# Recurrence output in four chunks of 256 tokens, three of them finished inside the mixing rounds

## Chip, cores and metric

The kernel runs on the eight cores of one Trainium2 chip, with no exchange between them: each core takes one window of 1,024 tokens of one of four sequences and writes 512 of them. The time is device microseconds of the slowest core. Three runs of the kernel before gave 599.68 to 601.06 us, median 600.3.

## What is computed

Four layers follow one another, each with a residual sum and a layer norm (written `_layernorm`, epsilon 1e-5) behind it. The change touches the end of the second and the beginning and end of the third and fourth.

```python
x = L0_attn_hidden_states                                   # 4 x 1024 x 128
x = _layernorm(x + _L0_attn_ref(x, Wq, Wk, Wv, Wo))         # attention with a Taylor feature map
x = _layernorm(x + _L0_ffn_ref(x, wf, uf, bf, wi, ...))     # recurrence over the 4 sequences
x = _layernorm(x + _L1_attn_ref(x, ln1_w, tm_mix_k, ...))   # 4 layers of time and channel mixing
x = _layernorm(x + _L1_ffn_ref(x, W1, b1, phases, ...))     # feed-forward with sines

# _L0_ffn_ref: c over the 4 sequences, then the output
def step(c, xt):
    ft = sigmoid(xt @ wf.T + c @ uf.T + bf)
    it = sigmoid(xt @ wi.T + c @ ui.T + bi)
    gt = tanh(xt @ wc.T + c @ uc.T + bc)
    return ft * c + it * gt
h = tanh(x @ wo.T + c_final @ uo.T + bo)

# _L1_ffn_ref
imag = w_imag * sin(theta + hidden * 0.1)
quantum_phase = cos(theta) * w_real + sin(theta) * w_imag
out = relu(hidden + quantum_phase * imag * 0.1) @ W2 + b2
```

## The kernel before

Three functions each hold one block of five instruction streams, one for each engine, written out by hand; a block begins on an engine when all engines have ended the one before. `attention` takes the first 346 us. `recurrence` (346 to 406 us) steps over the four sequences, called b, each of 1,024 tokens in two halves of 512 (a). `mixing_and_feed_forward` takes the rest.

In `recurrence`, TensorE computes for each b and half the gate products from x (`gates_from_x`, L800) and from the state (`gates_from_state`, L807), ScalarE the three gates (L871), and VectorE the next state (`next_state`, L907 to L913). Between them stand the last attention output, its layer norm (`normalise_rows`, L126, with the power on GpSimd, L120), and the turn of its rows (`turn_x1`, L147, copied on ScalarE at L153). `take_own` (L140) picks this core's own sequence on VectorE into `stream`, `turn_own` (L814) transposes it on TensorE and ScalarE copies it (L881). For the last b, TensorE runs the gate products from x for both halves, those from the state for half 0, `turn_own`, those for half 1, then a bias row (L825) and the own rows (L827) for both halves, then the state's part (L833). ScalarE applies Tanh to each half (L887) and afterwards computes two small sines (L729, L731, with a table load) and `decay` (L735, with another). VectorE adds the residual (L941), computes the statistics (L103, L110, L113), and normalises all eight tiles (L126) into `x2`. Meanwhile GpSimd folds vectors into the mixing weights (L996, nine products, the last of 2,048 columns).

In `mixing_and_feed_forward`, 16 rounds (4 layers of 4 chunks of 256 tokens) are pipelined by slots: in slot s each engine runs, in one fixed order, steps of round s (`tm_statistics`), s-1 (aggregate, epsilon, power, normalise, turn, keys, running maximum L1616, GpSimd's three subtractions L1842, L1847, L1852), s-2 (exponentials, scans, `divide` L1653), s-3 and s-4. The feed-forward part (`ff`) follows from slot 19 on for two chunks; its sines (L1473) and `add_wave` (L1748) are in slots 21 and 22. VectorE's order in a slot ends with `add_logs`, `add_wave`, `add_channel_mix`, `running_maximum`, `divide`, `cap_cr`, `tm_statistics`; GpSimd's with `old_argument`, `new_argument`, `lead_argument`. `phase_coefficient` (L1532 to L1537) stands on VectorE ahead of slot 16. Chunk s of `x2` is first read by `tm_statistics(s)` at the end of slot s, and again by `tm_normalise` and `add_time_mix`.

Of the kernel before, what the change touches and what calls it, by code (L numbers as in the profile page):

```python
# [6 lines left out]
ALU = mybir.AluOpType  # L7
# [3 lines left out]
P = 128  # L11
NB, T = 4, 1024
# [29 lines left out]
MOMENT_STEPS = 3  # L42


def recurrence_constants(nc, keep, sb):
# [8 lines left out]
    for n in ("w_in", "own_done", "att_out", "att_added", "moments_done", "rstd_done", "x1_done", "x1_turned", "x1_T_done"):  # L54
        keep["rec"][n] = sem(n)
# [669 lines left out]
def phase_waves_and_decay(nc, act, mix, ff):  # L725
# [5 lines left out]
    nc.scalar.activation(cosine[:, :], cosine[:, :], ACT.Sin, scale=SIN_SCALE).then_inc(ff["phase_waves"], 1)  # L731

# [5 lines left out]
def recurrence(nc, io, keep):  # L738
# [5 lines left out]
    with ExitStack() as ctx:  # L744
# [14 lines left out]
        hidden, summed = sb("hidden", [P, NT, C]), sb("summed", [P, NT, C])  # L759
# [4 lines left out]
        misc_tok = misc[:, :].rearrange("p (n c) -> p n c", c=C)  # L764
        gate_ps = [ps(f"gate_ps_{n}") for n in GATES]

# [6 lines left out]
        out_ready, hidden_done, sum_done = sem("out_ready"), sem("hidden_done"), sem("sum_done")  # L773
# [19 lines left out]
        def _(pe):  # L793
# [29 lines left out]
            def output_from_own(a):  # L823

                nc.tensor.matmul(misc_tok[:, half_tiles[a], :], ones_row[:, :], out_bias[:, None, :].to_broadcast([1, HT, C]), start=True, stop=False)  # L825
                for n in range(a * HT, (a + 1) * HT):
                    nc.tensor.matmul(misc[:, cols(n)], own_T[:, cols(n)], w_out[:, :], start=False, stop=False)  # L827

            def output_from_state(a):

                pe.wait_ge(state_done, state_count(NB, a))
                for n in range(a * HT, (a + 1) * HT):
                    mm = nc.tensor.matmul(misc[:, cols(n)], state[:, cols(n)], u_out[:, :], start=False, stop=(n == (a + 1) * HT - 1))  # L833
                mm.then_inc(out_ready, 1)
# [6 lines left out]
            for b in range(1, NB):  # L841
                gates_from_state(b, 0)
                if b == 1:
                    pe.wait_ge(first_bias_done, 1)
                    pe.wait_ge(last_done, QUARTERS)
                    attention_out(nc, keep, LAST, misc)
                elif b == LAST:
                    turn_own()
                gates_from_state(b, 1)
                if b == 2:  # L850
                    turn_x1(nc, pe, keep, LAST, misc)
                if b + 1 < NB:
                    for a in range(HALVES):
                        gates_from_x(b + 1, a)
            pe.wait_ge(own_T_done, 1)
            pe.wait_ge(const, 1)
            for a in range(HALVES):
                output_from_own(a)
            for a in range(HALVES):
                output_from_state(a)  # L860

        @block.scalar
        def _(act):
# [13 lines left out]
            for b in range(NB):  # L877
                gates(b, 0)
                if b == LAST:
                    act.wait_ge(own_turned, 1)  # L880
                    nc.scalar.copy(own_T[:, :], misc[:, :]).then_inc(own_T_done, 1)  # L881
                gates(b, 1)
                if b == 2:
                    copy_x1_T(nc, act, keep, LAST, misc)
            for a in range(HALVES):
                act.wait_ge(out_ready, a + 1)
                nc.scalar.activation(hidden[:, half_tiles[a], :], misc_tok[:, half_tiles[a], :], ACT.Tanh).then_inc(hidden_done, 1)  # L887
            phase_waves_and_decay(nc, act, keep["mix"], keep["ff"])

        @block.vector  # L890
        def _(dve):
# [53 lines left out]
            for a in range(HALVES):  # L945
                normalise_rows(nc, dve, rec, NB + a, summed, x2, half_tiles[a])
# [1055 lines left out]
```

## Time and profile before

| | |
|---|---|
| median of three runs | 600.3 us |
| profiled execution | 599.56 us |
| its longest span (core 3) | 597.7 us |
| its shortest span (core 5) | 583.2 us |
| VectorE, ScalarE, TensorE busy on core 3 | 65%, 75%, 87% |

Read the spans of the cores first, since the slowest one is the time, and then the timeline of the stage in question: a share of busy time is a mean over stages with different limits. A row of the timeline gives the start, the duration, engine, line, operation, tiles and count, and in brackets how long the engine was idle before it and what ended that.

### The profile page before, as it was taken

What the parts mean: (1) busy time and instruction counts of PE and PEld (TensorE: products, weight loads), DVE (VectorE), ACT (ScalarE), POOL (GpSimd) and SP (SyncE); (2) the same over time, 40 slices, a digit from 0 to 9 for tenths busy, and PEclk for the clock granted to TensorE, in tenths of its full rate; (3) what the DMA queues carried; (4) which work ended last, traced back from release to release, by engine and by line L of the source; (5) the groups of instructions that cost most, each with busy time, mean ns of one, the idle gap of its engine ahead of it and who ended that gap; (6) DMA issues with size and microseconds to landing.
All of it is one profiled execution on the core that took longest, in us unless ns stands there. A gap on an engine that the chain in (4) does not pass through costs nothing. (4 is left out here: it accounts for less than half of the span.)

```text
span 597.7 us, 10526 instructions; the slowest of 8 cores (583.2 to 597.7 us)
## 1 busy us (share of the span) xinstructions
PE 522.1 (87%) x3496; PEld 281.0 (47%) x3496; DVE 391.4 (65%) x985; ACT 449.1 (75%) x743; POOL 138.4 (23%) x175
## 2 busy tenths in 40 slices
PE   2956999999999999999999999974799899895865
PEld 1622333333343333343334334442678788774654
DVE  1511444455768546775466659975799999988466
ACT  1444999999989999989999932452589888884545
POOL 8000000000001000010000101923566566555234
PEclk9957999999999999999999989985799999997679
DMA  7899987758776788778771146000000000000000
GB/s 181 213 138 235 197 177 158 150 125 184 167 161 135 127 174 188 166 98 179 115 156 26 20 99 196 2 0 1 1 1 2 1 2 2 2 2 0 0 2 18
DMA packets 22263, 56.75 MB, mean 95 GB/s; under 512 B 6209, under 2 KB 8642, under 8 KB 21954
## 3 DMA queue, kind: packets, MB, share of 16 engines
q1 hardware_dynamic: 22178, 56.03, 45.5%
q8 instruction: 28, 0.46, 0.4%
q14 instruction: 25, 0.20, 0.2%
q10 hardware_dynamic: 32, 0.07, 0.1%
HBM read 34.84 MB, written 17.04 MB: 87 GB/s over the span
## 5 line engine op out<-in xcount | busy, mean ns | idle before, releaser
L511 ACT ACTIVATE att_probs<-att_slot 128x1024 f32<-128x1024 f32 (+2 forms) x320 | 269.2, 997 | 22.3 <-PE att_slot L419 16.0
L619 DVE SCALAR_TENSOR_TENSOR att_probs<-att_probs,att_causal 128x256 f32<-128x256 f32 x192 | 96.3, 512 | 109.7 <-ACT att_probs L511 108.3
L449 PE MATMUL att_sums<-att_probs,att_v_strips 128*32 128x512 f32 (+3 forms) x1536 | 158.8, 502 | 0.9 <-issue 0.6
L419 PE MATMUL att_slot<-att_q_rows,att_k_rows 49*128 49x512 f32 (+3 forms) x768 | 130.7, 409 | 15.3 <-DMA att_k_rows<-parts 7.9
L419 PEld LDWEIGHTS att_slot<-att_q_rows,att_k_rows 49*128 49x128 f32 x768 | 63.6, 189 | 140.4 <-ACT att_probs L511 108.4
L120 POOL TENSOR_TENSOR rec_rstd<-rec_var_eps,rec_neg_half 128x8 f32<-128x8 f32 (+1 forms) x6 | 9.9, 1644 | 362.5 <-DVE rec_var_eps L113 362.5
L449 PEld LDWEIGHTS att_sums<-att_probs,att_v_strips 128*32 128x32 f32 x1536 | 33.8, 108 | 50.5 <-issue 42.3
L496 ACT ACTIVATE att_hi<-att_slot 128x1024 fp32r<-128x1024 f32 x16 | 16.4, 1025 | 26.3 <-PE att_slot L375 17.3
L1285 PE MATMUL mix_ring<-mix_c_xk,mix_from_ck 128*128 128x256 f32 x112 | 29.7, 411 | 6.6 <-DVE mix_c_xk L1594 6.6
L532 DVE SCALAR_TENSOR_TENSOR att_lo<-att_slot,att_hi 128x1024 fp32r<-128x1024 f32 x16 | 19.6, 1225 | 19.7 <-ACT att_hi L496 19.7
L593 DVE TENSOR_TENSOR y_strips<-att_sums,att_before 128x512 f32<-128x512 f32 x32 | 22.0, 686 | 11.2 <-PE att_sums L449 11.2
L1302 PE MATMUL mix_ring<-mix_from_cv,mix_relu 128*128 128x128 f32 x224 | 27.5, 276 | 1.8 <-ACT mix_relu L1445 1.4
L1302 PEld LDWEIGHTS mix_ring<-mix_from_cv,mix_relu 128*128 128x128 f32 x224 | 27.0, 192 | 3.4 <-ACT mix_relu L1445 2.8
L375 PE MATMUL att_slot<-den,att_wq 128*128 128x512 f32 x32 | 18.4, 702 | 10.6 <-DMA att_wk<-in_wkT 10.5
L1285 PEld LDWEIGHTS mix_ring<-mix_c_xk,mix_from_ck 128*128 128x128 f32 x112 | 21.2, 199 | 11.9 <-DVE mix_c_xk L1594 9.4
L1441 ACT ACTIVATE mix_relu<-mix_ring 128x256 f32<-128x256 f32 x56 | 19.8, 378 | 4.2 <-PE mix_ring L1285 4.1
L611 DVE RECIPROCAL att_weight<-den 128x128 f32<-128x128 f32 x24 | 22.7, 945 | 0.0
L1445 ACT ACTIVATE mix_relu<-mix_relu 128x256 f32<-128x256 f32 x56 | 21.8, 419 | 0.4
L1560 DVE TENSOR_SCALAR mix_cm_xn<-stream,mix_cm_moments,mix_cm_rstd 128x128 f32<-128x128 f32 x30 | 18.5, 655 | 1.9 <-POOL mix_cm_rstd L1830 1.1
L871 ACT ACTIVATE rec_gate_forget<-rec_gate_ps_forget,rec_gate_bias 128x512 f32<-128x512 f32 x6 | 4.1, 688 | 20.4 <-PE rec_gate_ps_forget L807 20.4
L1842 POOL TENSOR_TENSOR mix_e_old<-mix_top 128x256 f32<-128x256 f32 x16 | 11.1, 694 | 35.2 <-DVE mix_top L1616 35.2
L1248 PE MATMUL mix_ring<-mix_from_identity,mix_tm_xn 128*128 128x128 f32 x32 | 6.5, 286 | 13.4 <-DVE mix_tm_xn L1560 13.4
(238 smaller groups left out, 861.3 us busy)
## 6 DMA issues: line engine op xcount, KB each, us to landing
att_q_rows<-parts SPq DMA_DIRECT2D x96, 128.0 KB, 4.1
att_k_rows<-parts SPq DMA_DIRECT2D x96, 128.0 KB, 6.7
parts<-att_hi SPq DMA_DIRECT2D x16, 512.0 KB, 3.3
parts<-att_lo SPq DMA_DIRECT2D x16, 512.0 KB, 4.0
den<-in_xT SPq DMA_DIRECT2D x4, 512.0 KB, 9.9
rec_x_in_tok<-in_x SPq DMA_DIRECT2D x4, 512.0 KB, 5.9
num<-y_strips SPq DMA_DIRECT2D x63, 32.0 KB
den<-y_strips SPq DMA_DIRECT2D x63, 32.0 KB
```

Of the source, the lines that this page charges most:

```text
L419: mm = nc.tensor.matmul(slot[:, to:to + queries.stop - queries.start], k_rows[gi % 2][rows, h, keys], q_rows[gi % 2][rows, h, queries], st ...
L449: mm = nc.tensor.matmul(sums[STRIP * h:STRIP * h + STRIP, from_:to], v_strips[:, j, HPG * gi + h, :], probs[i % RING][:, h, from_ - lo_:to ...
L511: nc.scalar.activation(probs_of(m), scores_of(g, m), ACT.Square).then_inc(squared, 1)
L532: nc.vector.scalar_tensor_tensor(lo[n % STAGES][:, :], source[:, :], 1.0 if n % 2 else SCALE, hi[n % STAGES][:, :].bitcast(F32), ALU.mult, ...
L593: nc.vector.tensor_tensor(y_strips[:, gi % 2, halves[a]].rearrange("p (n t) -> p n t", t=P), sums[:, halves[a]].rearrange("p (n t) -> p n ...
L611: nc.vector.reciprocal(weight[:, :], tile_n(den)).then_inc(weight_done, 1)
L619: nc.vector.scalar_tensor_tensor(diag, diag, 1.0, causal[:, None, :].to_broadcast([P, n_heads_of(m), P]), ALU.add, ALU.mult).then_inc(prob ...
L1285: nc.tensor.matmul(bank_of(r, "c_keys", f), w_ck[:, of_layer(r, FFN, f)], of(c_xk, r), start=True, stop=True).then_inc(kk_ready[f], 1)
L1302: mm = nc.tensor.matmul(bank_of(r, "c_values")[:, cols(t)], of(relu[f], r)[:, cols(t)], w_cv[:, of_layer(r, FC * C, f)], start=(f == 0), s ...
L1441: nc.scalar.activation(of(relu[f], r), bank_of(r, "c_keys", f), ACT.Relu).then_inc(relu_done[f], 1)
L1445: nc.scalar.activation(of(relu[f], r), of(relu[f], r), ACT.Square).then_inc(squared[f], 1)
L1560: ins = nc.vector.tensor_scalar(norm["xn"][r % HELD][:, t, :], token_tile(buf, r, t), norm["moments"][r % HELD][:, t, 0:1], norm["rstd"][r ...
```

## The change

The recurrence output is computed in four chunks of 256 tokens (`REC_CT` = 2 tiles) in place of two halves. Tanh writes straight into `x2`. TensorE's order for the last b becomes: gate products from x, `turn_own`, gate products of half 0, own products of chunks 0 and 1, gate products of half 1, state products of chunks 0 and 1, own and then state products of chunks 2 and 3, which lie in gate banks. `turn_x1` moves ahead of the gate products of half 1 of b = 2, and ScalarE's copies with it. Only chunk 0 is summed and normalised in this block. Chunks 1 to 3 are finished in slots 1 to 3 of the mixing rounds: `finish_sum` on VectorE ahead of `running_maximum`, `finish_power` on GpSimd ahead of `old_argument`, `finish_rows` on VectorE behind `running_maximum`, with a wait for its own end. `decay` is computed at the start of the mixing block and negated in slot 1. The two small sines and `phase_coefficient` move to slot 21, ahead of the first large sine and the first `add_wave`. The tiles `hidden` and `summed` go.

```diff
+REC_CT = 2
...
+def finish_sum(nc, dve, keep, c):
+
+    rec, x2 = keep["rec"], keep["x2"]
+    dve.wait_ge(rec["hidden_done"], c + 1)
+    here = slice(c * REC_CT, (c + 1) * REC_CT)
+    nc.vector.tensor_tensor(x2[:, here, :], keep["stream"][:, here, :], x2[:, here, :], ALU.add).then_inc(rec["sum_done"], 1)
+    dve.wait_ge(rec["sum_done"], c + 1)
+    row_statistics(nc, rec, x2, here)
+    mean_and_variance(nc, dve, rec, NB + c, here)
+
+
+def finish_power(nc, pool, keep, c):
+    one_over_deviation(nc, pool, keep["rec"], NB + c, slice(c * REC_CT, (c + 1) * REC_CT))
+
+
+def finish_rows(nc, dve, keep, c):
+    here = slice(c * REC_CT, (c + 1) * REC_CT)
+    normalise_rows(nc, dve, keep["rec"], NB + c, keep["x2"], keep["x2"], here).then_inc(keep["rec"]["x2_done"], 1)
...
+        out_tok = lambda c: (misc[:, 0:REC_CT * C], misc[:, BANK:BANK + REC_CT * C], gate_ps[0][:, 0:REC_CT * C],
+                             gate_ps[1][:, 0:REC_CT * C])[c].rearrange("p (n c) -> p n c", c=C)
...
+            def output_from_own(c):
+
+                if c >= HALVES:
+                    pe.wait_ge(gates_done, gate_count(LAST, 0, c - HALVES))
...
+            gates_from_state(2, 0)
+            turn_x1(nc, pe, keep, LAST, misc)
+            gates_from_state(2, 1)
+            for a in range(HALVES):
+                gates_from_x(LAST, a)
+            turn_own()
+            gates_from_state(LAST, 0)
             pe.wait_ge(own_T_done, 1)
             pe.wait_ge(const, 1)
-            for a in range(HALVES):
-                output_from_own(a)
-            for a in range(HALVES):
-                output_from_state(a)
+            output_from_own(0)
+            output_from_own(1)
+            gates_from_state(LAST, 1)
+            output_from_state(0)
+            output_from_state(1)
+            output_from_own(2)
+            output_from_own(3)
+            output_from_state(2)
+            output_from_state(3)
...
+            for b in range(2):
+                for a in range(HALVES):
+                    gates(b, a)
+            gates(2, 0)
+            copy_x1_T(nc, act, keep, LAST, misc)
+            gates(2, 1)
+            act.wait_ge(own_turned, 1)
+            nc.scalar.copy(own_T[:, :], misc[:, :]).then_inc(own_T_done, 1)
             for a in range(HALVES):
-                act.wait_ge(out_ready, a + 1)
-                nc.scalar.activation(hidden[:, half_tiles[a], :], misc_tok[:, half_tiles[a], :], ACT.Tanh).then_inc(hidden_done, 1)
-            phase_waves_and_decay(nc, act, keep["mix"], keep["ff"])
+                gates(LAST, a)
+            for c in range(NT // REC_CT):
+                act.wait_ge(out_ready, c + 1)
+                here = slice(c * REC_CT, (c + 1) * REC_CT)
+                nc.scalar.activation(x2[:, here, :], out_tok(c), ACT.Tanh).then_inc(hidden_done, 1)
...
+            finish_sum(nc, dve, keep, 0)
+            finish_rows(nc, dve, keep, 0)
...
+            decay_rates(nc, act, mix)
...
+                if s == FIRST_FF + 7:
+                    phase_waves(nc, act, keep["ff"])
                 ff(s - 7, sine_of, 0)
...
+                if s == FIRST_FF + 7:
+                    phase_coefficient()
                 ff(s - 7, add_wave, 0)
                 ff(s - 5, fs_aggregate)
                 whole(s - 4, add_channel_mix)
+                if 1 <= s < NCH:
+                    finish_sum(nc, dve, keep, s)
+                if s == 1:
+                    negate_decay()
                 at(s - 1, running_maximum)
+                if 1 <= s < NCH:
+                    finish_rows(nc, dve, keep, s)
+                    dve.wait_ge(keep["rec"]["x2_done"], s + 1)
...
             for s in range(ROUNDS + 11):
-                if s == ROUNDS:
-                    phase_coefficient()
                 slot(s)
...
+                if 1 <= s < NCH:
+                    finish_power(nc, pool, keep, s)
                 at(s - 1, old_argument)
```

## Rows read from the trace of the kernel before

**Rows 1.** Spans of the cores and their mean granted TensorE clock.

```profile
core 3: 597.7 us, clock 0.936
...
core 6: 596.6 us, clock 0.936
```

**Rows 2.** Timeline of core 3, end of the recurrence.

```profile
383.42 2.06 DVE L140 SCALAR_TENSOR_TENSOR stream<-den,rec_own,stream 128x1024 f32<-128x1024 f32 x1
...
394.42 0.69 DVE L913 TENSOR_TENSOR rec_state<-rec_kept,rec_added 128x512 f32<-128x512 f32 x1
...
405.81 0.06 DVE L1522 MEMSET mix_neg_half<- 128x2 f32 x1 [0.33 <-PEq L744]
```

**Rows 3.** Timeline of core 6, end of the recurrence.

```profile
383.63 4.05 POOL L996 TENSOR_TENSOR mix_from_ck<-mix_from_ck,mix_from_vectors 128x2048 f32<-128x2048 f32 x1
384.14 4.62 DVE L140 SCALAR_TENSOR_TENSOR stream<-den,rec_own,stream 128x1024 f32<-128x1024 f32 x1
...
385.04 1.02 PE L800 MATMUL rec_gate_ps_cell<-num,rec_w_x_cell 128*128 128x512 f32 x2
...
388.82 1.09 PE L814 MATMUL rec_misc<-rec_identity,stream 128*128 128x128 f32 x8 [0.18 <-DVE stream L140]
...
389.75 1.02 PE L807 MATMUL rec_gate_ps_forget<-rec_state,rec_w_c_forget 128*128 128x512 f32 x2
...
392.42 1.12 PE L825 MATMUL rec_misc<-rec_out_bias,rec_ones_row 1*128 1x512 f32 x2
...
393.47 1.16 PE L827 MATMUL rec_misc<-rec_w_out,rec_own_T 128*128 128x128 f32 x8
393.97 0.69 DVE L913 TENSOR_TENSOR rec_state<-rec_kept,rec_added 128x512 f32<-128x512 f32 x1
...
405.33 0.06 DVE L1522 MEMSET mix_neg_half<- 128x2 f32 x1 [0.33 <-PEq L744]
```

**Rows 4.** Timeline of core 6, first mixing rounds, VectorE and GpSimd.

```profile
405.60 0.49 DVE L1542 BATCH_NORM_STATS2 mix_tm_stats<-x 128x6 f32<-128x128 f32 x2
...
406.40 0.17 DVE L1554 TENSOR_SCALAR mix_tm_var_eps<-mix_tm_moments 128x2 f32<-128x2 f32 x1
...
407.48 0.60 DVE L1560 TENSOR_SCALAR mix_tm_xn<-x,mix_tm_moments,mix_tm_rstd 128x128 f32<-128x128 f32 x2 [0.91 <-POOL mix_tm_rstd L1830]
...
412.16 0.75 DVE L1616 TENSOR_TENSOR_SCAN mix_top<-mix_from_vectors,mix_top,mix_k 128x256 f32<-128x256 f32 x1 [4.08 <-ACT mix_k L1381]
...
420.77 0.75 DVE L1616 TENSOR_TENSOR_SCAN mix_top<-mix_from_vectors,mix_top,mix_k 128x256 f32<-128x256 f32 x1 [1.25 <-ACT mix_k L1381]
...
421.61 0.71 POOL L1842 TENSOR_TENSOR mix_e_old<-mix_top 128x256 f32<-128x256 f32 x1 [2.40 <-DVE mix_top L1616]
...
430.49 0.74 DVE L1616 TENSOR_TENSOR_SCAN mix_top<-mix_from_vectors,mix_top,mix_k 128x256 f32<-128x256 f32 x1
...
435.20 0.73 POOL L1858 TENSOR_TENSOR mix_e_new_v<-mix_e_new,mix_v 128x256 f32<-128x256 f32 x1
435.28 1.43 DVE L1560 TENSOR_SCALAR mix_cm_xn<-stream,mix_cm_moments,mix_cm_rstd 128x128 f32<-128x128 f32 x2
```

**Rows 5.** Busy time of core 3 in one steady round: PE, PEld, DVE, ACT, POOL.

```profile
439.81:448.95 9.14, 8.46 (x53) 7.43 (x52) 8.68 (x29) 8.18 (x24) 5.58 (x8) 1.00 0.00 1
```

**Rows 6.** Timeline of core 3, round 16: output product and its sum.

```profile
539.85 0.71 PE L1279 MATMUL mix_ring<-mix_from_o,mix_gated 128*128 128x128 f32 x4 [1.90 <-DVE mix_gated L1653]
...
541.60 0.42 DVE L1657 TENSOR_TENSOR stream<-mix_ring,stream 128x256 f32<-128x256 f32 x1
```

**Rows 7.** Timeline of core 3, ScalarE: a small sine, and the Sin table.

```profile
401.21 0.20 ACT L729 ACTIVATE ff_from_sine<-ff_from_whole 128x4 f32<-128x4 f32 x1
...
581.82 1.28 ACT L1473 ACT_TABLE_LOAD   x1
```

**Rows 8.** Core 6, half a microsecond each: busy PE first; clock third from the end.

```profile
398.50:399.00 0.50, 0.05 (x1) 0.00 (x0) 0.50 (x1) 0.41 (x1) 0.00 (x0) 1.00 0.00 0
...
400.50:401.00 0.50, 0.00 (x0) 0.00 (x0) 0.50 (x2) 0.48 (x3) 0.37 (x1) 0.76 0.00 0
```

## What the change should do to the time

> **What bounds the kernel now.** I read the spans of the cores first: the slowest decides, and the eight lie from 583.2 to 597.7 us, core 3 last, core 6 at 596.6 [rows 1]. The profiled execution took 599.56 us, 1.86 us more than core 3's span. It lies 0.74 us under the median of the three runs (600.3), so a sum made against it is a little low for a median. About 0.2% (1.2 us) is what a measurement of this kernel can tell from no change. The chain of waits follows only the last tenth of the span, so the two stages that the change touches have to be read from the timeline.
>
> The first is the end of the recurrence. On core 3 the last state is written at 395.1 us and the next block begins at 405.81 [rows 2]. In these 10.7 us the output products, Tanh, the residual sum, the statistics and eight normalisations run almost one after the other, in two halves of 512 tokens, and TensorE has nothing to do for most of it. Core 6 shows the same from 394.7 to 405.33 [rows 3].
>
> The second is the mixing rounds. In a steady round VectorE is busy 8.68 of 9.14 us [rows 5]: it is the bound, and work added to it there shows almost whole. Only the first rounds have gaps: VectorE waits 4.08 us ahead of the first running maximum and 1.25 us ahead of the second; ahead of the third there is none (core 6, [rows 4]).
>
> **Part 1, the end of the recurrence.** What has to be done before the block ends is now one chunk of 256 tokens: a sum (0.42 us for this form, L1657 in [rows 6]), then the chain statistics, aggregate, epsilon, power on GpSimd, normalise, which for 256 tokens takes 405.60 to 408.08, 2.48 us [rows 4]. With 0.05 us between, 2.95 us after the last state; the block change adds 0.33 [rows 3].
>
> But the last state itself comes later, since the turn of the own rows now stands ahead of the gate products of half 0, and the own products of chunks 0 and 1 ahead of the gate products of half 1. Here the cores differ. On core 6 the own rows are late: L140 takes 4.62 us because GpSimd's fold of w_ck (4.05 us) runs beside it, and the turn starts at 388.82 as soon as it ends [rows 3]. Before, the half 0 gates had gone ahead of that. Now they take the place that half 1 has in [rows 3]: from 389.75 to 392.42. Then the own products: before, a bias of 512 columns took 1.05 (392.42 to 393.47) and four tiles about 1.1; in two chunks of 256 the columns are the same and one start more, 2.35 us. So half 1 begins at 394.8 instead of 389.75, 5.05 later, and the last state ends at 399.7 instead of 394.66. Plus 2.95 and 0.33: the next block starts at 403.0 instead of 405.33, **-2.35 us**. The last Tanh stands beside this: own and state products of chunks 2 and 3 and two Tanh end at about 402.3, just inside, and 2 us later if TensorE ran at half clock there.
>
> On core 3, L140 met no fold and took 2.06 us; the own rows are there at 385.48 [rows 2]. The same steps from a turn at 385.6 give gates at 386.5, own products to 391.55, last state 4.91 later (389.75 to 394.66 in [rows 3]) at 396.45, next block at 399.7 instead of 405.81: **-6.1 us**. The other six cores show both lengths of L140 in equal number: 0, 2 and 7 are like core 6 (about 4.6 us), 1, 4 and 5 like core 3.
>
> The turn of x1 that moves up lets TensorE reach the turn of the own rows earlier, but there it waits for L140: no gain on either kind. The earlier copy delays the gates of half 1 of block 2 by one copy, before VectorE wants them: nothing. The Sin table and its two activations leave ScalarE's tail, where VectorE ended last anyway: nothing. Loading the logarithm table and the decay at the start of the mixing block costs ScalarE about 1.5 us (a load is 1.28 [rows 7]) while its first copy there waits for the transpose of rows normalised 2.75 us after the block starts [rows 3, 4]: hidden; without that cover it would cost 1.5.
>
> **Part 2, the rounds.** Rounds 1, 2 and 3 each get a sum, statistics, aggregate and epsilon on VectorE (0.42 + 0.03 + 0.97 from 405.60 to 406.57 = 1.42 us [rows 4]) ahead of the running maximum, a power on GpSimd ahead of its three subtractions, and two normalisations behind the running maximum, which every later step of the round on VectorE then queues behind, `divide` first, whose product is what round s+1 begins with on TensorE and VectorE. The normalisations take 0.60 alone, but 1.43 when they start just after a GpSimd tensor_tensor of 0.73 (at 435.2 in [rows 4]), and they stand exactly where GpSimd starts three of these: L1842 starts 0.1 us after the running maximum ends [rows 4].
>
> Round 1: 1.42 goes into the gap of 4.08, and the new `negate_decay` too; the two normalisations delay only the statistics of the next chunk, of which GpSimd's queue takes up a part: 0 to 0.9, I take 0.3. Round 2: 1.42 against a gap of 1.25, then 0.60 to 1.43, then 0 to 0.7 if `divide` itself has to wait for the next subtraction (0.71): 0.8 to 2.3, I take 1.9, near the upper end because the order there is the one of 435.2. Round 3: no gap, 1.42 + 0.60 to 1.43 + 0 to 0.7: 2.0 to 3.55, I take 2.5, since the product behind `divide` had to wait for TensorE before and now finds it free. Together 2.8 to 6.75, **+4.7 us**. Steady rounds do not take it up [rows 5].
>
> The Trainium skill (SBUF — State Buffer, section "SBUF: two separate sides") says that the port pair of VectorE and GpSimd is an exclusive lock, taken for a whole instruction by whoever starts first, also by a VectorE operation with two SBUF inputs. By this rule `divide` waits for GpSimd's third subtraction too in both rounds, and the sum would be 5.5 in place of 4.7.
>
> **Part 3, the phase coefficient.** In round 16 the output product ends at 540.56, and L1657, which adds it, starts at 541.60 [rows 6]: the four small operations of the coefficient stand between. Without them **-1.0 us** (0.5 to 1.04); the steps behind L1657 follow it one by one. They go to round 21, ahead of the first `add_wave`, where VectorE waits for the Sin table (1.28 us at 581.82) and the first sine [rows 7]. The load is needed there anyway; the two small sines come between it and the first large one, 0.20 us each and partly overlapped [rows 7], on ScalarE, which is on the chain there: **+0.3 us** (0 to 1.0 if the small operations on VectorE, which follow, meet GpSimd).
>
> **Sum.** Core 6: -2.35 + 4.7 - 1.0 + 0.3 = +1.65, 596.6 to 598.25. Core 3: -6.1 + 4.0 = -2.1, 595.6. So core 6 becomes the slowest, 0.55 us over core 3 of before: 598.25 + 1.86 = 600.1. Against the median instead of the profiled execution it is 600.85. I take the middle, **600.4 us**: no change that can be measured.
>
> **Rivals.** *Faster: the own rows are not late.* If L140 misses the fold on the slow cores (2.06, not 4.62 us), the turn on core 6 starts 2.6 earlier: 598.25 - 2.6 = 595.65, 597.5 with the 1.86. It decides whenever L140 ends before TensorE has finished the gate products from x. For it: four cores of eight show it, and the order of these two queues is not touched. Against: the other four, and the slowest of eight is taken. The rounds at 3.1 in place of 4.7 would give 598.5 and count here too.
>
> *Slower: TensorE loses its clock while it waits for the own rows.* On core 6 it finished its products by 386.06 [rows 3], earlier still with the turn of x1 moved up, and now has nothing until 388.82: 2.8 us or more. After the last output product, by 399.0, the granted clock of this core fell from full to half (2.4 to 1.2 GHz) between 400.5 and 401.0, some 2.2 us later [rows 8]. If it falls here, the transposes (0.93) and six gate products (2.67) take up to twice as long: up to +3.6; with the clock back half way +1.8, or 601.9 with the rest of the sum unchanged, 602.2 against the middle that I took. It decides where the wait is longer than about 2 us. Against: the gap is near the limit, and three of four such cores may escape it. The upper end of part 2 (+2.0) gives 602.1 and counts here too.
>
> The Trainium skill (TensorE: Matmul & The Clock Gate, Part 1) says that a hardware monitor halves the clock according to how busy the engine has been lately; that speaks against this change, which lets TensorE stop inside the stage.
>
> **How the numbers follow.** Forecast (about 600.4, its own range 599.1 to 601.6): 0.38. Faster (597.5 to 598.5): 0.32. Slower (about 602): 0.30. The range that leaves out no more than 2 in 10 goes from 597.0 to 603.2; ends of parts 1 and 2 together reach further only if they all fall on one side. Faster by over 0.2%: 0.33; within: 0.35; slower: 0.32.
>
> **What will show it.** Start of the mixing block: about 2.4 earlier on cores with L140 at 4.6 us, 6 earlier on those with 2.1. The time from the first running maximum to the fifth: longer by 4 to 5 us; if by under 3, part 2 is wrong. The two normalisations of a chunk: 1.4 us for the pair in rounds 2 and 3. Round 16 shorter by 1.0. The turn of the own rows ended by VectorE on the slow cores, and its clock. The forecast is wrong if the slow cores all have the short L140, or the clock falls in that wait.

## The result, and the profile after

The changed kernel takes 605.12 us in the median, the kernel before 599.63 us beside it: ratio 1.0097, 95% interval 1.0081 to 1.0113. It is 1% slower, where no measurable change was forecast. The profiled execution took 606.31 us.

The spans first; the columns are the core, its span and its mean granted TensorE clock [rows 1].

```profile
core 2: 604.3 us, clock 0.937
...
core 4: 594.3 us, clock 0.944
```

Core 2 is the slowest, and seven of the eight cores are of one kind: the step on the own rows (now L141) takes 4.62 us on them. Only on core 4 does it take 2.06. The end of the recurrence on core 2, from the timeline (start, duration, engine, line, operation, idle time before it); it answers to core 6 of before [rows 3]:

```profile
384.40 4.05 POOL L1020 TENSOR_TENSOR mix_from_ck<-mix_from_ck,mix_from_vectors 128x2048 f32<-128x2048 f32 x1
384.46 1.02 PE L824 MATMUL rec_gate_ps_cell<-num,rec_w_x_cell 128*128 128x512 f32 x2
384.91 4.62 DVE L141 SCALAR_TENSOR_TENSOR stream<-den,rec_own,stream 128x1024 f32<-128x1024 f32 x1
...
389.59 1.97 PE L838 MATMUL rec_misc<-rec_identity,stream 128*128 128x128 f32 x8 [4.11 <-DVE stream L141]
391.35 1.92 PE L831 MATMUL rec_gate_ps_forget<-rec_state,rec_w_c_forget 128*128 128x512 f32 x2
393.06 1.71 PE L831 MATMUL rec_gate_ps_input<-rec_state,rec_w_c_input 128*128 128x512 f32 x2
394.61 1.02 PE L831 MATMUL rec_gate_ps_cell<-rec_state,rec_w_c_cell 128*128 128x512 f32 x2
...
402.22 0.69 DVE L947 TENSOR_TENSOR rec_state<-rec_kept,rec_added 128x512 f32<-128x512 f32 x1
...
405.09 0.38 ACT L922 ACTIVATE x<-rec_gate_ps_input 128x256 f32<-128x256 f32 x1
...
406.02 0.06 DVE L1550 MEMSET mix_neg_half<- 128x2 f32 x1 [0.35 <-PEq L768]
```

TensorE has nothing to do for 4.11 us, and then turns the own rows in 1.97 us, which took 1.09 in [rows 3]; the first two gate products take 1.92 and 1.71 instead of 1.02. The windows of the same core say why (length, busy time of PE, PEld, DVE, ACT and POOL, then the granted clock):

```profile
387.00:387.50 0.50, 0.00 (x0) 0.00 (x0) 0.50 (x1) 0.00 (x0) 0.50 (x1) 1.00 0.00 0
388.00:388.50 0.50, 0.00 (x0) 0.00 (x0) 0.50 (x1) 0.00 (x0) 0.50 (x2) 0.50 0.00 0
393.00:393.50 0.50, 0.50 (x2) 0.34 (x1) 0.00 (x0) 0.20 (x1) 0.00 (x0) 0.50 0.00 0
394.50:395.00 0.50, 0.50 (x2) 0.19 (x1) 0.21 (x1) 0.19 (x1) 0.00 (x0) 1.00 0.00 0
```

The clock is full (2.4 GHz) at 387, half (1.2 GHz) from 388, in the middle of the wait, and full again only after 394. On cores 0, 1 and 7 the same wait, 4.12 us, ends with the clock still full: the turn takes 1.09 us there, the clock falls behind it (on core 0 at 391.2) and is half until 394.6. To compare stages between cores I count from the last variance of the recurrence (the 128x8 step of L114), which the change leaves alone. The mixing block began 36.2 us after it on the late cores of the kernel before. After, it begins 36.1 to 36.2 us after it on cores 2, 3, 5 and 6, 35.4 on 0, 1 and 7, and 29.3 on core 4 (35.8 before). So on four of the seven late cores the change has gained 0.1 us by then, on three 0.8.

The loss is mostly in the rounds. Core 2, the round that finishes chunk 2, and the start of the next ones [rows 4]:

```profile
421.90 0.75 DVE L1650 TENSOR_TENSOR_SCAN mix_top<-mix_from_vectors,mix_top,mix_k 128x256 f32<-128x256 f32 x1
422.00 1.16 POOL L121 TENSOR_TENSOR rec_rstd<-rec_var_eps,rec_neg_half 128x2 f32<-128x2 f32 x1 [1.75 <-DVE rec_var_eps L114]
423.20 1.23 DVE L127 TENSOR_SCALAR x<-x,rec_moments,rec_rstd 128x128 f32<-128x128 f32 x2 [0.54 <-POOL rec_rstd L121]
424.30 0.72 POOL L1893 TENSOR_TENSOR mix_lead<-mix_k,mix_top 128x256 f32<-128x256 f32 x1
424.46 0.85 DVE L1687 TENSOR_TENSOR mix_gated<-mix_top_sum,mix_bottom 128x256 f32<-128x256 f32 x1
425.36 1.22 PE L1303 MATMUL mix_ring<-mix_from_o,mix_gated 128*128 128x128 f32 x4 [4.09 <-DVE mix_gated L1687]
...
434.95 0.75 DVE L1650 TENSOR_TENSOR_SCAN mix_top<-mix_from_vectors,mix_top,mix_k 128x256 f32<-128x256 f32 x1
...
438.40 0.88 PE L1303 MATMUL mix_ring<-mix_from_o,mix_gated 128*128 128x128 f32 x4 [2.99 <-DVE mix_gated L1687]
...
447.68 0.74 DVE L1650 TENSOR_TENSOR_SCAN mix_top<-mix_from_vectors,mix_top,mix_k 128x256 f32<-128x256 f32 x1
```

The division (L1687) begins 2.56 us after the running maximum (L1650) and takes 0.85 us; before it began 0.67 after it and took 0.40. The output product, with which TensorE begins its round, waits for it. Gaps between running maxima, first to fourth: 8.6, 9.7 and 9.6 us before (core 6), 9.0, 13.05 and 12.7 us after. From the fourth on they agree, but for two that are 0.25 us longer and the last, round 16, which is 0.23 shorter on core 2 than on core 6 of before.

### The profile page after: what moved, and what is told of

Read it like the earlier page. It is cut to its first block and busy times, and to the rows that moved or that the text cites. A ratio compares the mean times of both kernels' runs of the same rounds, so it can differ in the third digit from the quotient of the medians.

```text
span 604.3 us, 10541 instructions; the slowest of 8 cores (591.5 to 604.3 us)
## 1 busy us (share of the span) xinstructions
PE 526.2 (87%) x3500; PEld 282.2 (47%) x3500; DVE 391.9 (65%) x989; ACT 447.5 (74%) x744; POOL 140.0 (23%) x177
## 5 line engine op out<-in xcount | busy, mean ns | idle before, releaser
L1303 PE MATMUL mix_ring<-mix_from_o,mix_gated 128*128 128x128 f32 x60 | 10.8, 307 | 11.6 <-DVE mix_gated L1687 11.6
L1594 DVE TENSOR_SCALAR mix_cm_xn<-stream,mix_cm_moments,mix_cm_rstd 128x128 f32<-128x128 f32 x30 | 16.8, 601 | 2.0 <-POOL mix_cm_rstd L1871 1.3
L1416 ACT COPY mix_v<-mix_ring 128x256 f32<-128x256 f32 x16 | 6.0, 372 | 16.1 <-PE mix_ring L1291 16.1
```

Of the source, the lines that this page charges most:

```text
L1594: ins = nc.vector.tensor_scalar(norm["xn"][r % HELD][:, t, :], token_tile(buf, r, t), norm["moments"][r % HELD][:, t, 0:1], norm["rstd"][r ...
```

## The experiments

Times are medians beside the kernel before in the same session (598.7 us for the first four runs, 598.9 for the next four, 599.5 for the last two). The changed kernel's row is beside 599.6. Since the sessions differ, runs are compared by what they take over the kernel before, each with about 1 us of uncertainty by its interval.

| run | us | us over before | ratio to before, 95% |
|---|---|---|---|
| changed kernel | 605.1 | 5.5 | 1.0081 to 1.0113 |
| e1 all finished in the recurrence | 603.5 | 4.8 | 1.0054 to 1.0097 |
| e2 own rows first | 599.0 | 0.3 | 0.9992 to 1.0023 |
| e3 before, own rows first | 598.1 | -0.5 | 0.9978 to 1.0015 |
| e4 turn back | 600.0 | 1.3 | 1.0009 to 1.0041 |
| e5 rows behind the division | 600.4 | 1.5 | 1.0013 to 1.0063 |
| e6 finishing in the gaps | 599.1 | 0.2 | 0.9988 to 1.0030 |
| e7 TensorE kept busy | 603.0 | 4.1 | 1.0047 to 1.0098 |
| e8 phase part back | 607.1 | 8.2 | 1.0127 to 1.0181 |
| e9 = e2 + e6 | 592.4 | -7.1 | 0.9853 to 0.9919 |
| e10 = e9 + e4 | 591.6 | -7.9 | 0.9846 to 0.9911 |

**e1: all chunks finished at the end of the recurrence.**

```diff
-            finish_sum(nc, dve, keep, 0)
-            finish_rows(nc, dve, keep, 0)
+            for c in range(NT // REC_CT):
+                finish_sum(nc, dve, keep, c)
+            for c in range(NT // REC_CT):
+                finish_rows(nc, dve, keep, c)
...
-            finish_power(nc, pool, keep, 0)
+            for c in range(NT // REC_CT):
+                finish_power(nc, pool, keep, c)
...
-                if 1 <= s < NCH:
-                    finish_sum(nc, dve, keep, s)
...
-                if 1 <= s < NCH:
-                    finish_rows(nc, dve, keep, s)
-                    dve.wait_ge(keep["rec"]["x2_done"], s + 1)
...
-                if 1 <= s < NCH:
-                    finish_power(nc, pool, keep, s)
```

> The changed kernel, but all four chunks are finished (sum, statistics, power, rows) at the end of the recurrence, and the rounds hold none of it. Theory A (each of chunks 2 and 3 costs its round more than its own instructions last, because the power and the rows stand ahead of the old argument and of the division): the gaps between running maxima go from 8.9, 13.05 and 12.7 us back to about 8.6, 9.7 and 9.6, together -6.8; the end of the recurrence takes three more sums of 1.4 us and three more row steps of 0.6 us, less the 0.8 us of waiting that they fill, +5.2 us; so -1.6 us in all, 603.5 us. Theory B (the work costs the same wherever it stands): the recurrence gets 6.8 us longer, 605 us. Theory C (the gaps in the rounds come from something else in the change, such as the phase part or the clock): the gaps stay above 12 us, and the time goes to about 610 us.

Measured: gaps 8.86, 9.71, 9.58 us on four cores and no longer on the others, block start 40.7 to 40.9 us on cores with late own rows and half clock (36.1 with one chunk), 603.5 us. So the rounds' extra length is the finishing there, and nothing else in the change (C falls). The work is cheaper in the recurrence: 4.7 us there against 6.6 in the rounds (B falls). The times alone wouldn't tell A from B, since the intervals of this run and the changed kernel overlap; the rows do.

**e2 and e3: GpSimd waits for the own rows.** The same line in the changed kernel and in the kernel before:

```diff
+    pool.wait_ge(own_done, NB)
     scaled("ck", "ck", vectors[:, :, NORM2], FFN)
```

> The changed kernel, with one wait more: GpSimd doesn't start its 4.05 us product for the fourth layer of mixing weights before VectorE has taken the own rows of the last batch. Theory A (VectorE's step on the own rows lies behind that product, TensorE waits for it and comes back at half clock): the step takes 2.06 us on all eight cores, the turn 1.09 us, no core is at half clock there, and the mixing block starts about 29.3 us after the last variance, as the one early core had it, where the others had 35.4 to 36.2: -6.5 us, 598.6 us. Theory B (the wait costs only its own length, the clock falls anyway): turn at 1.97 us, -2.6 us, 602.5 us. Theory C (GpSimd's later product delays the phase fractions and with them the last states by as much): no change, 605 us.

> The kernel before, with the same one wait on GpSimd. There the own rows are turned behind the gates of the first half, so a late step on them should cost little: Theory A: block start 36.2 us after the last variance becomes 35.7, as on the early cores of the kernel before, -0.5 us, 599.1 us. Theory B (a late step costs the kernel before as much as it costs the changed one): -6 us, 593.6 us. Theory C (the later product delays the phase fractions and the states): up to +2 us.

In e2, core 6 of the timeline shows the order turned round:

```profile
386.48 1.27 DVE L141 SCALAR_TENSOR_TENSOR stream<-den,rec_own,stream 128x1024 f32<-128x1024 f32 x1
...
387.80 1.09 PE L838 MATMUL rec_misc<-rec_identity,stream 128*128 128x128 f32 x8 [0.77 <-DVE stream L141]
387.83 3.61 POOL L1020 TENSOR_TENSOR mix_from_ck<-mix_from_ck,mix_from_vectors 128x2048 f32<-128x2048 f32 x1 [1.82 <-DVE stream L141]
387.86 3.60 DVE L709 TENSOR_SCALAR ff_from_part<-ff_from_turns 128x4 f32<-128x4 f32 x1
388.73 1.02 PE L831 MATMUL rec_gate_ps_forget<-rec_state,rec_w_c_forget 128*128 128x512 f32 x2
...
401.87 0.06 DVE L1551 MEMSET mix_neg_half<- 128x2 f32 x1 [0.35 <-PEq L768]
```

The step takes 1.27 us (2.06 on four other cores), TensorE waits 0.77 us and keeps its clock, and a phase step of 128x4, which nobody waits for yet, stands behind the product instead (3.60 us). Block start 29.3 to 30.4 us on all eight cores, at least 5.0 us earlier than on the late cores of the changed kernel, and the time falls by 5.2 us.

On six cores the second gap is also 12.0 us instead of 13.05 (the first is 9.15 instead of 8.91). Core 0 shows why, in the round that finishes chunk 2:

```profile
408.66 0.71 POOL L121 TENSOR_TENSOR rec_rstd<-rec_var_eps,rec_neg_half 128x2 f32<-128x2 f32 x1 [1.75 <-DVE rec_var_eps L114]
408.72 0.75 DVE L1651 TENSOR_TENSOR_SCAN mix_top<-mix_from_vectors,mix_top,mix_k 128x256 f32<-128x256 f32 x1
409.40 0.90 DVE L127 TENSOR_SCALAR x<-x,rec_moments,rec_rstd 128x128 f32<-128x128 f32 x2
...
410.34 0.76 DVE L1688 TENSOR_TENSOR mix_gated<-mix_top_sum,mix_bottom 128x256 f32<-128x256 f32 x1
```

Here the power starts 0.06 us ahead of the running maximum and takes 0.71 us, the rows follow without a wait, and the division ends 2.38 us after the running maximum began. On all eight cores of the changed kernel the power starts 0.10 to 0.17 us behind it, takes 1.09 to 1.16, and the division ends at 3.4. The same holds for every core of e4, e7 and e8 but one, where the two start together: power ahead, 12.0 to 12.3 us; power behind, 13.05 or more.

In the kernel before the same line moves the block start of late cores from 36.2 to 35.8 and no time that can be measured: there the late rows were covered by the gates of half 0, and the change uncovered them. Theory A holds in both.

**e4: the turn of the own rows back behind the gates of half 0.**

```diff
-            turn_own()
             gates_from_state(LAST, 0)
+            turn_own()
+            gates_from_state(LAST, 1)
             pe.wait_ge(own_T_done, 1)
...
             output_from_own(1)
-            gates_from_state(LAST, 1)
...
             gates(2, 1)
+            gates(LAST, 0)
             act.wait_ge(own_turned, 1)
             nc.scalar.copy(own_T[:, :], misc[:, :]).then_inc(own_T_done, 1)
-            for a in range(HALVES):
-                gates(LAST, a)
+            gates(LAST, 1)
```

> The changed kernel, with the turn of the own rows and ScalarE's copy of it back behind the gates of the first half, as before; own products of chunks 0 and 1 behind the gates of the second half. Theory A (the turn moved up is what eats the gain in the recurrence on late cores): states of the first half 23.1 us after the last variance where they came at 27.9; block start about 29.5 to 30 us after the last variance on late cores where it was 36.1: -6.2 us, 599 us. Theory B (the order of the turn doesn't matter; the deferral gave nothing): block start stays at 35 to 36 us, 605 us.

Measured: states of half 0 at 23.1 us on the two late cores again, block start 30.9 there and 28.3 to 29.2 on the others, 600.0 us. So deferring three chunks is worth 5 to 7 us at the end of the recurrence, and the new order, with the turn of the own rows and the own products moved up, took nearly all of that away on cores with late own rows. The run moves both back and doesn't part them.

**e7: the same wait, but TensorE busy in it.** Three products whose result is overwritten:

```diff
+            for n in range(NG):
+                nc.tensor.matmul(misc[:, halves[n % HALVES]], w_x[n][:, :], x1_T(LAST)[:, halves[n % HALVES]], start=True, stop=True)
             turn_own()
```

> The changed kernel, with three products of 128x512 more on TensorE (0.86 us each, 2.57 us; their result is overwritten) ahead of the turn of the own rows, where TensorE stood still for 4.11 us on late cores. Theory A (TensorE's clock falls because it stands still there, and the return at half clock costs time of its own): with 1.5 us of standing still left, turn 1.09 us and gate products 1.02 us on late cores, where they were 1.97 and 1.92 on half of them; block start about 33.7 us after the last variance where it was 36.1; early cores up to 1.9 us later (31.2 where 29.3); -2 us, 603 us. Theory B (the clock falls for another reason, or its fall is hidden): block start stays at 35.4 to 36.2 us, 605 us.

Core 2 of it, TensorE and the start of the next block:

```profile
387.61 1.02 PE L881 MATMUL rec_misc<-num,rec_w_x_cell 128*128 128x512 f32 x2
390.17 1.09 PE L838 MATMUL rec_misc<-rec_identity,stream 128*128 128x128 f32 x8 [1.54 <-DVE stream L141]
391.10 1.02 PE L831 MATMUL rec_gate_ps_forget<-rec_state,rec_w_c_forget 128*128 128x512 f32 x2
...
404.23 0.06 DVE L1552 MEMSET mix_neg_half<- 128x2 f32 x1 [0.35 <-PEq L768]
```

The own rows are as late as ever (4.62 us on all five late cores), but the turn takes 1.09 and the gates 1.02, and the block starts at 33.7 us instead of 36.1. So the clock alone costs 2.4 us on a late core, and 1.7 on those that started at 35.4. On the early cores the products stand in the way: block start 30.7 to 31.9 us instead of 29.3. The time falls from 5.5 to 4.1 us over the kernel before, but the two intervals overlap, so that gain is not shown by the times. That the clock stays full where TensorE is kept busy agrees with the Trainium skill (TensorE: Matmul & The Clock Gate, Part 1): the clock follows how busy the engine has been lately.

**e5 and e6: the same finishing, at other places in the rounds.** e5 puts the rows behind the division, and changes nothing else:

```diff
-                if 1 <= s < NCH:
-                    finish_rows(nc, dve, keep, s)
-                    dve.wait_ge(keep["rec"]["x2_done"], s + 1)
                 ff(s - 5, fs_add_eps)
                 mixed_at(s - 2, divide)
...
                 ff(s - 6, round_off, 0)
+                if 1 <= s < NCH:
+                    finish_rows(nc, dve, keep, s)
+                    dve.wait_ge(keep["rec"]["x2_done"], s + 1)
                 at(s, tm_statistics)
```

> The changed kernel, with the rows of chunks 1 to 3 put behind the division of their round instead of ahead of it; sum and power stay. Theory A (most of the rounds' extra length comes from the division, which stood behind the wait for the power and the rows and then beside GpSimd's three subtractions): the division starts 0.7 us after the running max where it was 2.56, lasts 0.40 us where it was 0.85; what is left is the sum (1.4 us ahead of the next running max) and the rows (0.6 us): gaps about 11.5 and 11.6 us where they were 13.05 and 12.7; -2.6 us, 602.5 us. Theory B (the instructions added are what is paid, wherever they stand in the round): gaps stay at 12.7 to 13 us, 605 us.

Core 2 of e5, the second running maximum and what follows:

```profile
414.77 0.75 DVE L1650 TENSOR_TENSOR_SCAN mix_top<-mix_from_vectors,mix_top,mix_k 128x256 f32<-128x256 f32 x1
415.44 0.40 DVE L1687 TENSOR_TENSOR mix_gated<-mix_top_sum,mix_bottom 128x256 f32<-128x256 f32 x1
...
415.90 1.22 PE L1303 MATMUL mix_ring<-mix_from_o,mix_gated 128*128 128x128 f32 x4 [1.77 <-DVE mix_gated L1687]
416.07 1.23 DVE L127 TENSOR_SCALAR x<-x,rec_moments,rec_rstd 128x128 f32<-128x128 f32 x2 [0.23 <-POOL rec_rstd L121]
...
426.00 0.75 DVE L1650 TENSOR_TENSOR_SCAN mix_top<-mix_from_vectors,mix_top,mix_k 128x256 f32<-128x256 f32 x1
```

The division is back at 0.67 us after the running maximum, with 0.40 us. The pair of rows costs the same 1.23 us, but beside the output product. Gaps 11.2 and 10.2 us, 1.8 and 2.5 less than in the changed kernel, and the time falls by 4.0. I had expected 11.5 and 11.6. The 11.6 counted a sum that isn't in the third gap: the sum of chunk 3 lies ahead of the third running maximum, in the second gap, and 9.6 with the rows' 0.6 is the 10.2 measured. In the changed kernel TensorE also went on at half clock behind its wait of 2.99 us (0.50 at 439.0 on core 2), and in e5 the clock stays full there; what that was worth no run separates, since the division alone ends 2.3 us earlier in e5.

e6 moves the finishing one round ahead, into time in which VectorE stood still:

```diff
-                if 1 <= s < NCH:
-                    finish_sum(nc, dve, keep, s)
+                if s == 1:
+                    finish_sum(nc, dve, keep, 1)
+                    finish_sum(nc, dve, keep, 2)
+                    finish_rows(nc, dve, keep, 1)
+                if s == 2:
+                    finish_sum(nc, dve, keep, 3)
...
                 at(s - 1, running_maximum)
+                if s == 1:
+                    finish_rows(nc, dve, keep, 2)
                 if 1 <= s < NCH:
-                    finish_rows(nc, dve, keep, s)
                     dve.wait_ge(keep["rec"]["x2_done"], s + 1)
...
                 at(s, tm_statistics)
+                if s == 2:
+                    finish_rows(nc, dve, keep, 3)
...
-                if 1 <= s < NCH:
-                    finish_power(nc, pool, keep, s)
+                for c in {1: (1, 2), 2: (3,)}.get(s, ()):
+                    finish_power(nc, pool, keep, c)
```

> The changed kernel, with the finishing moved into VectorE's gaps one round earlier: sums of chunks 1 and 2 and the rows of chunk 1 ahead of the first running max (where VectorE stood still for 2.75 us), rows of chunk 2 behind it, the sum of chunk 3 ahead of the second one (1.25 us still there before the change), its rows at the end of that round. Theory A (same instructions, but in time that VectorE has spare): first running max 6.9 to 7.2 us into the block, gaps 8.9, 9.7 to 10.3 and 9.6 us: -5.5 to -6.3 us, 599.2 us. Theory B (the work is paid wherever it stands): three gaps together still 34 to 35 us, 605 us.

Core 0 of e6, VectorE ahead of the first running maximum, and the second and third:

```profile
407.39 0.42 DVE L731 TENSOR_TENSOR x<-stream,x 128x256 f32<-128x256 f32 x1
...
408.72 0.42 DVE L731 TENSOR_TENSOR x<-stream,x 128x256 f32<-128x256 f32 x1
...
410.06 0.60 DVE L127 TENSOR_SCALAR x<-x,rec_moments,rec_rstd 128x128 f32<-128x128 f32 x2
...
411.63 0.75 DVE L1650 TENSOR_TENSOR_SCAN mix_top<-mix_from_vectors,mix_top,mix_k 128x256 f32<-128x256 f32 x1 [0.89 <-ACT mix_k L1407]
...
420.62 0.75 DVE L1650 TENSOR_TENSOR_SCAN mix_top<-mix_from_vectors,mix_top,mix_k 128x256 f32<-128x256 f32 x1
...
430.33 0.74 DVE L1650 TENSOR_TENSOR_SCAN mix_top<-mix_from_vectors,mix_top,mix_k 128x256 f32<-128x256 f32 x1
```

Two sums and a pair of rows fit ahead of the first running maximum, with 0.89 us to spare; gaps 9.0, 9.7 and 9.6 us, those of the kernel before but for 0.4 in the first. The same instructions cost 0.4 us here and 6.9 in the changed kernel.

**e8: the phase sines and the coefficient back where they were.**

```diff
                 nc.scalar.activation(x2[:, here, :], out_tok(c), ACT.Tanh).then_inc(hidden_done, 1)
+            phase_waves(nc, act, keep["ff"])
...
-                if s == FIRST_FF + 7:
-                    phase_waves(nc, act, keep["ff"])
...
-                if s == FIRST_FF + 7:
-                    phase_coefficient()
...
             for s in range(ROUNDS + 11):
+                if s == ROUNDS:
+                    phase_coefficient()
```

> The changed kernel, with the phase sines back at the end of the recurrence and the phase coefficient back ahead of round 16. Theory A (the move gave 0.45 us in round 16 and cost 0.5 us behind it and 0.25 us each in the gaps 8 and 11): last gap 9.1 becomes 9.5 to 9.7 us, the tail behind the last running max 0.5 us shorter, the gaps of 9.50 back to 9.25: together -0.5 us, 604.6 us. Theory B (the move is worth its 1.0 us as forecast): 606 us. Theory C (the sines with their table load delay the mixing block's start): +1.3 to +2 us, 606.5 us.

C holds, on core 5:

```profile
404.58 0.60 DVE L127 TENSOR_SCALAR x<-x,rec_moments,rec_rstd 128x128 f32<-128x128 f32 x2 [0.82 <-POOL rec_rstd L121]
...
405.00 1.28 ACT L750 ACT_TABLE_LOAD   x1
406.29 0.21 ACT L750 ACTIVATE ff_from_sine<-ff_from_whole 128x4 f32<-128x4 f32 x1
406.40 0.19 ACT L752 ACTIVATE ff_from_cosine<-ff_from_cosine 128x4 f32<-128x4 f32 x1
...
406.93 0.06 DVE L1549 MEMSET mix_neg_half<- 128x2 f32 x1 [1.76 <-PEq L768]
```

VectorE is done at 405.18 and the block waits 1.76 us for ScalarE. With chunks deferred, the load and the sines are the end of the recurrence, and the move that takes them away is worth 1.4 us there (4.5 us from the last state to the block, 3.1 without) and 0.25 to 0.5 us in round 16. The two gaps of 9.50 us stayed. The time is 2.7 us more than the changed kernel's, of which these rows explain 1.7 to 1.9.

**e9 and e10: the remedies together.**

> The changed kernel with both remedies: GpSimd's 4.05 us product waits for the own rows (alone: 599.0 us), and the finishing stands in VectorE's gaps a round earlier (alone: 599.1 us). Theory A (the two losses are separate, one in the recurrence, one in rounds 2 and 3): block start 29.3 to 30.4 us after the last variance, gaps 9.15, 9.7 and 9.6 us; 605.1 - 6.1 - 6.0 = 593.0 us, up to 593.8 because the run with the own rows first also had a second gap shorter by 1.0. Theory B (both take away the same loss, for example one fall of TensorE's clock that shows up in both places): 598 to 599 us.

> As the kernel with both remedies, and with the turn of the own rows back behind the gates of the first half. Theory A (with early own rows the early turn still costs something: the copy and the own products stand ahead of the second half's gates): block start 28.3 to 29.2 us after the last variance, as the early cores with the turn back had it, where the early turn gives 30.4: -1.4 us against the kernel without, 592 us. Theory B (with the own rows early the turn's place no longer matters): the same time as that kernel, 593 us.

592.4 and 591.6 us, 1.1 and 1.2% faster than the kernel before. In e9 the block starts at 29.3 to 30.5 us and the gaps are 8.9 to 9.2, 9.4 to 9.7 and 9.6, so the two losses are separate (B falls). The two remedies together save 12.6 us, where alone they saved 5.2 and 5.3. Part of the rest stands in round 16, which takes 8.2 to 8.6 us at full clock on seven of eight cores (8.9 to 9.1 in the changed kernel). Putting the turn back as well gives block starts of 28.3 to 29.2 us on six cores (30.0 and 30.2 on two); its 0.8 us lie inside the intervals.

## Why the prediction was wrong, step by step

- **Part 1, on late cores -2.35: failed.** The working took the gate products at 1.02 us and the turn at 1.09. With the clock kept (e7) the block starts at 33.7 instead of 36.2, 2.5 us earlier, so the order of the steps and their durations were right. In the changed kernel the clock fell in the wait and took 2.4 of it back: 36.1. The step that failed is the wait for the own rows: I noted it, and put what follows from it at nothing in the sum. It is the slower rival, to which I gave 0.30; its price of 1.8 lies between the 1.7 and the 2.4 measured. I took 2.8 us for the wait; it was 4.11, since with the turn of x1 moved up TensorE is done with its products 0.6 us after the step on the own rows begins, where it was 1.9 in [rows 3]. Nor do the runs bear out the limit of about 2 us that I read from [rows 8]: on cores 0, 1 and 7 the clock was still full at the end of that wait, fell behind the turn, and gate products ran at half clock all the same. None of the seven late cores escaped.
- **Part 1, on early cores -6.1: held** (core 4: 6.5). The faster rival didn't come about: with eight cores the slowest was a late one. In the profiles of e1 and e4 to e8, which leave that race as it was, two to five were late. That the last Tanh ends just inside (405.47, against VectorE's 405.66) held too.
- **Phase sines leave ScalarE's tail, "nothing": right for the order before, wrong beside the other parts.** e8 shows that without this move part 1 would lose 1.4 us more.
- **Part 2, rounds +4.7: failed in the rows and the division.** The three gaps grew by 0.37, 3.34 and 3.15 us, 6.85 in all, just above my upper bound of 6.75. The gaps part my terms otherwise than I listed them: the sum of a chunk lies in the gap ahead of its rows. So I had put 0.5 on the first gap, 3.15 on the second (rows and division of chunk 2, sum of chunk 3) and 1.1 on the third (rows and division of chunk 3 alone, at most 2.1). The third is the miss, 3.15 for 1.1. The second came near partly by luck: its output product starts 3.46 us after the running maximum instead of 1.13, so rows and division cost 2.3 where I took 1.7, which leaves 1.0 for the sum where I took 1.4. Sums, the rows' pair (1.23, inside 0.60 to 1.43) and the division queued behind it were as described. What the working left out is the wait ahead of the rows: the power starts as the running maximum does, takes 1.16 us (0.70 in round 1, where VectorE has no scan beside it), and VectorE stands still for 0.54 us. Where the power came first (e2), the second gap was 1.0 us shorter. And I let the division wait only in part: it began 0.16 us after GpSimd's third subtraction and took 0.85 instead of 0.40 in both rounds. The rule of the Trainium skill (SBUF — State Buffer, section "SBUF: two separate sides") says just that, and I had noted its sum of 5.5 beside mine without using it. In the third gap 1.8 of the 3.15 stand ahead of the output product; how the last 1.3 splits between the order of steps and the clock, which was half there, isn't settled.
- **Part 3, round 16, -1.0: too large.** 8.9 to 9.1 us where the kernel before had 9.3 to 9.7. The coefficient is gone, but TensorE comes back from its wait at half clock. I had read the 1.0 on core 3 [rows 6], one of two cores of before with full clock in that round (9.69); core 6, for which I used it, was at half clock there from 541 on and took 9.32. Output product and its sum on core 2 after:

```profile
548.30 1.23 PE L1303 MATMUL mix_ring<-mix_from_o,mix_gated 128*128 128x128 f32 x4 [1.90 <-DVE mix_gated L1687]
549.56 0.42 DVE L1691 TENSOR_TENSOR stream<-mix_ring,stream 128x256 f32<-128x256 f32 x1 [0.92 <-PE mix_ring L1303]
```

and on core 2 of e1:

```profile
538.18 0.71 PE L1306 MATMUL mix_ring<-mix_from_o,mix_gated 128*128 128x128 f32 x4 [1.91 <-DVE mix_gated L1690]
538.93 0.42 DVE L1694 TENSOR_TENSOR stream<-mix_ring,stream 128x256 f32<-128x256 f32 x1 [0.41 <-PE mix_ring L1306]
```

In e1, with the wait as long, the product takes 0.71 and the round 8.2 to 8.6 us, 1.1 to 1.5 less than the 9.69 of core 3: the step is worth the 1.0 at full clock. What decides which of the two clocks a kernel finds there wasn't tried.
- **Part 3, round 21, +0.3: not shown.** The stretch behind the last running maximum is 44.1 to 47.1 us before and 44.7 to 46.1 after: the cores of one run differ by far more than 0.3.
- **Not in the forecast:** two rounds of 9.50 instead of 9.24 us, on all cores of every kernel with the change, 0.5 us together. They are not the phase part (e8) and not the finishing in the rounds (e1); their cause is open.

With the measured sizes the sum for a late core is 598.25 + 2.3 (clock in part 1) + 2.2 (rounds) + 0.75 (round 16) + 0.5 = 604.0, with the 1.86 outside the span 605.9; the profiled execution took 606.3 and the median is 605.1.

## What to carry to other kernels

When a step moves ahead of work that used to cover a late input, price two things: the uncovered wait, and what TensorE does after it at half clock; a wait of four microseconds cost another 1.7 to 2.4 here. Work put into a round should stand where its engine waits, and behind the instruction that starts the other engines' round: the same finishing cost 6.9 us ahead of the division and 0.4 in the gaps. On a kernel timed by its slowest core, a race that one core in two loses is lost nearly every time; one wait on GpSimd settled it. A start 0.2 us later can lose a race as well: the power behind the running maximum instead of ahead of it cost 1.0 us in the second gap.

## What the runs showed of the hardware

- A VectorE step of 128x1024 took 1.27 us with GpSimd at rest, 2.06 where it started 0.51 us after a GpSimd product of 1.48 us (core 2 of e2) and 4.62 where it started 0.51 us after the one of 4.05 us; a step of 128x4 took 3.60 in the same place (e2). This agrees with the exclusive lock that the Trainium skill (SBUF — State Buffer, section "SBUF: two separate sides") tells of.
- GpSimd's power of 128x2 took 1.16 us (1.09 in e5) when it started 0.10 to 0.17 us after VectorE's scan, and 0.71 in e2 and e6 where it started 0.06 to 0.08 us ahead of one.
- With useless products in TensorE's wait (e7) the clock stayed full, and the next block began 2.4 us earlier on late cores.
- The same wait of 4.1 us ended with half clock on four cores of the changed kernel and with full clock on three; on those the clock fell within 0.2 us after the turn, while the gate products ran.
